# A batched LoRA and quantised-weight layer on one core: the order of the first stage, and where its small matrices are loaded

## Chip, cores and metric

One NeuronCore of a Trainium2 chip runs the whole program. The metric is the device time of one execution in microseconds (us), lower is better. The profile is one further execution, taken by the hardware profiler; its times are us from the start of its span.

## The reference

Eight batches of 512 rows of x (2048 columns) get a low-rank update chosen per batch, and the sum then goes through one linear layer whose weight is a stored matrix plus eight scaled integer matrices. All is float32.

```python
B_req, A_req = B[ids], A[ids]                        # ids: one of 64 adapters per batch, rank 16
x = x + einsum('bnr,bor->bno', einsum('bni,bri->bnr', x, B_req), A_req)
dW = einsum('i,ijk->jk', scale * wscale, wq) + dot(scale, zp)      # wq: 8 x 2048 x 2048 int32
db = einsum('i,ij->j', scale * bscale, bq) + dot(scale, zp)
out = x + einsum('bsi,oi->bso', x, weight + dW) + bias + db
```

## The kernel before

With V = I + weight + dW, the output is x V' + t G + bias, where t = x B' (16 columns per batch) and G = A' V' (16 rows per batch). V is built in the kernel; x and V are each held as two float16 parts of one scaled float32 value, and a product of them is three float16 products. Everything has the 2048 input features on the partitions, as 16 groups of 128.

**The first stage** builds the first half of V (1024 output features) and computes those outputs for the first two batches. Its units are:

- a *row*: 128 output features of V, `ROWS` = 8 rows. A row starts as 1 MB of `weight`; 16 *pieces* of wq (512 KB each, one half row of one adapter) are added to it by VectorE (`v_terms`, L897). Four slots hold pieces (`WQ_SLOTS`); SyncE loads a slot again when VectorE has used it. With the last piece the identity is added (L902). Then ScalarE sums absolute values (`v_abs`), VectorE makes a power-of-two scale (`v_scale`), ScalarE scales, TensorE transposes 16 blocks in four groups of four (`group`, L1195), ScalarE and VectorE write the two parts (`v_hi` L607, `v_lo` L877).
- a *block* of x: 128 rows of x, eight blocks (`FIRST`), treated alike (`x_abs`, `x_scale`, `x_scaled`, `x_turn`, `x_lo`). Its t follows (`t`), is split by VectorE into bfloat16 parts (`t_parts`, L929 to L942) and transposed.
- a *step*: two rows, that is 256 output features, four steps (`STEPS`). For each, TensorE computes G (`g`, L1213, 48 products) and VectorE splits it (`g_parts`, L948 to L956). ScalarE stores the parts to DRAM by six transfers (`store_g`, L350); POOL reads them back for two batches, together with three bias rows, into the stack `g_st` (`load_first_stacks`, L470).
- a *tile*: one block by one step, 32 tiles. TensorE does 48 products (L1280) into one of two accumulators and ends with one product of the stacks (L1289); the first tile of a step is ended only together with the second. ScalarE empties the accumulator (`evacuate`, L665), POOL multiplies by a row of inverse scales and stores (L477, L479).

A and B: eight adapters' matrices are loaded by SyncE after the first four pieces of wq are asked for; it first waits for the ids. B is scaled, transposed, split, written to DRAM and read back per batch by POOL (`load_bt`). A's absolute values are summed over the partitions by TensorE (`a_sum`, L1248), spread, and A is scaled and split.

What sets the order: one list, `first_steps`. Every step is given a place, counted in pieces (row r ends at 16(r+1)); the list is sorted by place, and each engine walks it and does the steps that are its own, in that order, waiting on semaphores. Only SyncE and POOL have orders of their own. The block after the first eight (`X_LAST_AT`) and the storing of the transposed blocks (`keep`) stand at its end.

After the first stage come loops over the other batches, which also build the second half of V (`group` again, for x blocks and rows, four transposes at a time between the products of a tile), and a last stage that forms pairs of blocks.

Of the kernel before, what the change touches and what calls it, by code (L numbers as in the profile page):

```python
# [19 lines left out]
def build_program(nc, x, ids, scale, wq, wscale, bq, bscale, zp, lora_a, lora_b, weight, bias, out):  # L20
# [8 lines left out]
    P = 128  # L29
    BATCHES, SEQ, D = x.shape  # L30
# [3 lines left out]
    KB = D // P  # L34
# [26 lines left out]
    a_v = lora_a.rearrange("n (k p) r -> n p k r", p=P)  # L61
# [10 lines left out]
    with ctx:  # L72
# [12 lines left out]
        a_nat = space[:, 0:D].rearrange("p (k c) -> p k c", k=KB)  # L85
# [19 lines left out]
        def eight(flat, n):  # L105
# [67 lines left out]
        ids_in, small_in, a_in, b_in, w_in = map(sem, ("ids_in", "small_in", "a_in", "b_in", "w_in"))  # L173
# [12 lines left out]
        g_done, g_free, g_ok, g_out = map(sem, ("g_done", "g_free", "g_ok", "g_out"))  # L186
        gs_first = sem("gs_first")
# [42 lines left out]
        place(0, B_STEPS + A_STEPS, 0)  # L230
# [110 lines left out]

        def group_view(bank):
            return bank[:].rearrange("p (m c) -> p m c", m=GROUP)

        def store_g(eng, piece, cols, parts):

            eng.wait_ge(g_ok, piece + 1)
            for row, part in enumerate(G_ROWS):
                r0 = row * RANK
                eng.dma_start(g_dram[:, r0:r0 + RANK, cols], parts[part]).then_inc(g_out, 16)  # L350
# [11 lines left out]
        def _(sp):  # L362
# [42 lines left out]
            for c in range(HALF // TILE):  # L405
                store_g(sp, STEPS + c, slice(HALF + c * TILE, HALF + (c + 1) * TILE),
                        half_parts(c))
            sp.wait_ge(g_out, 16 * G_STORES * (STEPS + HALF // TILE))
# [34 lines left out]
        def _(pool):  # L443

            pool.memset(ones[:], 1.0).then_inc(tile_done, 1)
# [6 lines left out]

            bt_flat = bt[:].rearrange("p k c -> p (k c)")
# [988 lines left out]
```

## Time and profile before

| | |
|---|---|
| time, median of 3 runs | 1670.09 us (1668.96 to 1670.96) |
| profiled execution | 1662.83 us, span 1661.3 us, mean granted TensorE clock 0.967 |
| busy share of the span | TensorE 90%, VectorE 60%, ScalarE 32%, GpSimd 20% |
| moved by DMA | 300.83 MB, mean 181 GB/s |
| first stage | up to 404.3 us of the span |

The stage that the change edits is about a quarter of the span, so shares over the span say little about it. The busy time of each engine in the stretches between the ends of two rows, and what ended the idle time before an instruction, are what to read.

### The profile page before, as it was taken

What the parts mean: (1) busy time and instruction counts of PE and PEld (TensorE: products, weight loads), DVE (VectorE), ACT (ScalarE), POOL (GpSimd) and SP (SyncE); (2) the same over time, 40 slices, a digit from 0 to 9 for tenths busy, and PEclk for the clock granted to TensorE, in tenths of its full rate; (3) what the DMA queues carried; (4) which work ended last, traced back from release to release, by engine and by line L of the source; (5) the groups of instructions that cost most, each with busy time, mean ns of one, the idle gap of its engine ahead of it and who ended that gap; (6) DMA issues with size and microseconds to landing.
All of it is one profiled execution on the core that took longest, in us unless ns stands there. A gap on an engine that the chain in (4) does not pass through costs nothing.

```text
span 1661.3 us, 23989 instructions
## 1 busy us (share of the span) xinstructions
PE 1494.4 (90%) x8946; PEld 835.4 (50%) x8946; DVE 1000.2 (60%) x1650; ACT 529.2 (32%) x824; POOL 329.9 (20%) x394
## 2 busy tenths in 40 slices
PE   0436889899999999999999999989999999999996
PEld 0425777787555545555455554434444444444442
DVE  2888887712677666776421223999656656666650
ACT  1545522322443444444422331222222222222220
POOL 0000111222112111121101212762212121222211
PEclk9857998999999999999999999999999999999998
DMA  9888888863888778887523333212222222222210
GB/s 213 299 304 301 282 314 313 274 250 116 301 313 282 266 256 306 312 286 274 190 103 122 111 122 114 98 64 69 98 95 83 80 92 78 83 91 101 97 64 26
DMA packets 108344, 300.83 MB, mean 181 GB/s; under 512 B 34795, under 2 KB 40637, under 8 KB 97122
## 3 DMA queue, kind: packets, MB, share of 16 engines
q1 hardware_dynamic: 77042, 190.10, 33.9%
q10 hardware_dynamic: 18032, 71.70, 11.5%
q0 software_dynamic: 13184, 37.86, 6.2%
q8 instruction: 56, 0.92, 0.2%
q14 instruction: 30, 0.25, 0.0%
HBM read 226.44 MB, written 73.18 MB: 180 GB/s over the span
## 4 chain that ended last, share of the span: by engine, by line
PE 54%; DMA 15%; DVE 15%; issue 7%; ACT 3%; DVEq 2%; ACTq 1%; SPq 1%; POOL 0%; POOLq 0%
PE tr L1369 18%; DMA wq_sb<-in_wq 14%; PE acc L1369 13%; PE acc L1296 12%; PE acc L1280 5%; DVE v_nat L897 4%; PE tr L1195 2%; PE g_ps L1213 2%; ACT xf L600 2%; DVEq L866 1%; DVE half L897 1%; DVE xf L1086 1%; PE tr L1375 1%; DVE xf L1084 1%; DVE vt L1098 1%
## 5 line engine op out<-in xcount | busy, mean ns | idle before, releaser
L1296 PE MATMUL acc<-vt,xt 128*128 128x512 f16 x2304 | 523.2, 379 | 0.0
L1296 PEld LDWEIGHTS acc<-vt,xt 128*128 128x128 f16 x2304 | 222.7, 98 | 234.6
L897 DVE SCALAR_TENSOR_TENSOR v_nat<-wq_sb,coef,v_nat 128x1024 f32<-128x1024 int32 x192 | 244.7, 1302 | 58.9 <-DMA wq_sb<-in_wq 57.3
L477 POOL TENSOR_TENSOR out_sb<-out_sb,v_inv 128x512 f32<-128x512 f32 (+1 forms) x88 | 93.9, 1067 | 608.8 <-ACT out_sb L665 608.6
L1369 PE MATMUL tr<-vt,wq_sb 128*128 128x512 f16 x672 | 151.5, 382 | 7.9 <-POOL vt L538 7.9
L564 POOL TENSOR_TENSOR xt<-xt,v_inv 128x512 f32<-128x512 f32 x56 | 70.7, 1263 | 398.4 <-ACT xt L817 397.8
L1369 PE MATMUL acc<-half,wq_sb 128*128 128x512 f16 x672 | 149.6, 379 | 0.0
L877 DVE TENSOR_TENSOR xt<-tr,xt 128x512 f16<-128x512 f32 x104 | 68.7, 687 | 113.7 <-ACT xt L607 113.7
L1280 PE MATMUL acc<-vt,half 128*128 128x256 f16 x1152 | 135.1, 280 | 0.5 <-ACT out_sb L665 0.5
L1280 PEld LDWEIGHTS acc<-vt,half 128*128 128x128 f16 x1152 | 115.2, 100 | 17.0 <-ACT out_sb L665 1.0
L665 ACT ACTIVATE out_sb<-acc,x_sc 128x512 f32<-128x512 f32 (+1 forms) x80 | 48.0, 600 | 222.0 <-PE acc L1301 130.6
L1369 PEld LDWEIGHTS tr<-vt,wq_sb 128*128 128x128 f16 x672 | 66.0, 98 | 89.1 <-issue 10.9
L1369 PEld LDWEIGHTS acc<-half,wq_sb 128*128 128x128 f16 x672 | 65.7, 98 | 79.4
L897 DVE SCALAR_TENSOR_TENSOR half<-wq_sb,coef,half 128x1024 f32<-128x1024 int32 x64 | 81.7, 1319 | 13.7 <-DMA wq_sb<-in_wq 13.6
L644 ACT ACTIVATE x_nat<-x_nat,x_sc 128x2048 f32<-128x2048 f32 x29 | 58.1, 2005 | 95.9 <-DVE x_sc L873 95.9
L607 ACT ACTIVATE xt<-tr 128x512 f16<-128x512 f32 x104 | 59.0, 597 | 88.2 <-PE tr L1195 88.2
L1296 PE MATMUL acc<-half,xt 128*128 128x512 f16 x384 | 84.2, 379 | 0.0
L1144 DVE TENSOR_TENSOR xf<-xf 128x512 f32<-128x512 f32 x56 | 84.0, 1538 | 0.0
L1369 PE MATMUL tr<-half,v_nat 128*128 128x512 f16 x336 | 74.8, 379 | 0.0
L1369 PE MATMUL acc<-vt,x_nat 128*128 128x512 f16 x336 | 74.8, 379 | 0.0
L1369 PE MATMUL tr<-vt,x_nat 128*128 128x512 f16 x336 | 74.8, 379 | 0.0
L1195 PE MATMUL tr<-ident,x_nat 128*128 128x128 f32 x464 | 70.4, 283 | 4.1 <-ACT x_nat L644 4.1
(177 smaller groups left out, 1788.7 us busy)
## 6 DMA issues: line engine op xcount, KB each, us to landing
wq_sb<-in_wq SPq DMA_DIRECT2D x256, 512.0 KB, 6.3
x_nat<-in_x ACTq DMA_DIRECT2D x29, 1024.0 KB, 7.4
xt_parts<-xt ACTq DMA_DIRECT2D x26, 1024.0 KB
wq_sb<-xt_parts SPq DMA_DIRECT2D x42, 512.0 KB, 4.0
out<-out_sb POOLq DMA_DIRECT2D x56, 256.0 KB, 2.9
out<-xt POOLq DMA_DIRECT2D x56, 256.0 KB, 2.8
v_nat<-in_weight SPq DMA_DIRECT2D x12, 1024.0 KB, 5.0
v_nat<-xt_parts SPq DMA_DIRECT2D x14, 512.0 KB, 4.1
```

The costliest lines, as they stand in the source:

```text
L477: pool.tensor_tensor(own, own, v_inv[:, cols], ALU.mult).then_inc(out_ready, 1)
L564: pool.tensor_tensor(own, own, v_inv[:, cols], ALU.mult).then_inc(pair_mult, 1)
L607: act.activation(dst, group_view(tr[bank]), ACT.Copy).then_inc(hi_done, 1)
L644: act.activation(place, place, ACT.Copy, scale=x_sc[:, scale_slot, 0:1]).then_inc(x_scaled, 1)
L665: act.activation(out_sb[:, parity, 0:size], acc[parity][:, 0:size], ACT.Copy, scale=inv).then_inc(acc_free, 1)
L877: dve.tensor_tensor(dst, group_view(tr[bank]), part_hi, ALU.subtract).then_inc(tr_free, 1)
L897: dve.scalar_tensor_tensor(dst, wq_sb[:, n % WQ_SLOTS, :], coef[:, 0, a:a + 1], dst, ALU.mult, ALU.add).then_inc(wq_used, 1)
L1144: dve.tensor_tensor(f_tile(2 + j), f_tile(2 + j), f_tile(j), ALU.subtract).then_inc(prep_step, 1)
L1195: last = pe.transpose(tr[bank][:, i * P:(i + 1) * P], src[:, k * P:(k + 1) * P], ident[:])
L1280: pe.matmul(bank, xt_first[q][:, px, k, :], vt0[:, pv, k, step * GP:(step + 1) * GP], start=(k == 0 and s == 0), stop=False)
L1296: pe.matmul(bank[:], xt[:, slot, px, k, :], vt[half][:, pv, k, col:col + TILE], start=(k == 0 and s == 0), stop=False)
L1369: last = pe.matmul(bank[:], x_part[:, px, k, :], v_part(pv, k), start=(start and k == 0 and s == 0), stop=False, skip_group_check=True)
```

## The change

1. **Contraction index.** The input feature at partition p in group k was k*128 + p and becomes p*16 + k. `group` therefore transposes every 16th column of its source instead of 128 neighbouring ones, wherever it is used, and A is loaded in rows of 16 neighbouring features (1 KB) instead of single ones (64 bytes).
2. **A and B** and the ids are loaded by POOL instead of SyncE, first all of B, then all of A.
3. **The bias column** (`b_col`) and the zero-point sum are made by VectorE at places 1.5 and 5.5 instead of ahead of the first piece; the first piece waits for two of the small loads instead of six.
4. **G's parts** are copied by POOL from SBUF to SBUF into the stack, twelve transfers a step behind two for the bias rows; the six stores to DRAM follow on POOL too. TensorE waits for each of the two batches' stacks by itself.
5. **New order.** x blocks every 6 pieces instead of 8; tiles every 3 instead of 4, each step's tiles not before 14 pieces past its second row; A's and B's steps earlier; other places changed by up to 3 pieces. POOL follows the same list.

```diff
-    a_v = lora_a.rearrange("n (k p) r -> n p k r", p=P)
+    a_v = lora_a.rearrange("n (p k) r -> n p (k r)", p=P)
...
-        a_nat = space[:, 0:D].rearrange("p (k c) -> p k c", k=KB)
+        a_raw = space[:, 0:D].rearrange("p (b e) -> p b e", b=BATCHES)
+        a_nat = space[:, 0:D].rearrange("p (b k r) -> p k b r", b=BATCHES, k=KB)
...
-        X_FIRST_AT, X_EVERY = 9, 8
+        X_FIRST_AT, X_EVERY = 9, 6
...
-        TILE_FIRST_AT, TILE_EVERY = 49, 4
-        B_STEPS = ((2, "b_abs"), (3.5, "b_scale"), (4, "b_turn"), (8, "b_lo"), (8.5, "b_out"))
-        A_STEPS = ((9.5, "a_abs"), (10, "a_sum"), (12.5, "a_scale"), (13, "a_spread"), (14.5, "a_scaled"),
-                   (16.5, "a_hi"), (20.5, "a_lo"), (22, "a_out"))
-        X_STEPS = ((0, "x_abs"), (2, "x_scale"), (2.5, "x_scaled"), (4.1, "x_turn"), (7.5, "x_lo"))
-        T_STEPS = ((7.8, "t"), (9.6, "t_parts"), (10.6, "tt"))
-        V_STEPS = ((0.5, "v_abs"), (3, "v_scale"), (3.1, "v_scaled"), (4.2, "v_turn"), (7.5, "v_lo"),
-                   (8, "v_spread"), (8.2, "v_rows"))
-        G_STEPS = ((8.9, "g"), (14, "g_parts"), (15, "g_store"))
-        TILE_STEPS = ((0, "tile"), (5, "evacuate"))
+        TILE_FIRST_AT, TILE_EVERY, TILE_AFTER_STEP = 48.5, 3, 14
+        BIAS_STEPS = ((1.5, "offsets"), (5.5, "bias_column"))
+        B_STEPS = ((2, "b_abs"), (3.5, "b_scale"), (4, "b_turn"), (8.5, "b_lo"), (9, "b_out"), (11.5, "b_load"))
+        A_STEPS = ((3, "a_abs"), (3.5, "a_sum"), (6, "a_scale"), (6.5, "a_spread"), (8, "a_scaled"), (10, "a_hi"), (14, "a_lo"), (15.5, "a_out"))
+        X_STEPS = ((0, "x_abs"), (1.8, "x_scale"), (2.25, "x_scaled"), (3.69, "x_turn"), (6.75, "x_lo"))
+        T_STEPS = ((7.05, "t"), (9.57, "t_parts"), (10.97, "tt"))
+        V_STEPS = ((0.5, "v_abs"), (3.5, "v_scale"), (3.6, "v_scaled"), (4.2, "v_turn"), (6.5, "v_lo"), (5.5, "v_spread"), (5.7, "v_rows"))
+        G_STEPS = ((8.9, "g"), (11, "g_parts"), (12.5, "stacks"))
+        TILE_STEPS = ((0, "tile"), (2.8, "evacuate"))
...
-        place(0, B_STEPS + A_STEPS, 0)
+        place(0, BIAS_STEPS + B_STEPS + A_STEPS, 0)
...
+        at = TILE_FIRST_AT
...
-            place(TILE_FIRST_AT + TILE_EVERY * n, TILE_STEPS, n)
+            if n % FIRST == 0:
+                at = max(at, 2 * (n // FIRST + 1) * PIECES + TILE_AFTER_STEP)
+            place(at, TILE_STEPS, n)
+            at += TILE_EVERY
...
-            sp.dma_start(ids_sb[:], ids.rearrange("(a b) -> a b", a=1)).then_inc(ids_in, 16)
-            sp.wait_ge(ids_in, 16)
-            for b in range(BATCHES):
-                n = sp.value_load(ids_sb[0:1, b:b + 1], min_val=0, max_val=lora_a.shape[0] - 1)
-                sp.dma_start(b_nat[b * RANK:(b + 1) * RANK, :],
-                             lora_b[bass.ds(n, 1)].rearrange("n r i -> (n r) i")).then_inc(b_in, 16)
-                sp.dma_start(a_nat[:, :, b * RANK:(b + 1) * RANK],
-                             a_v[bass.ds(n, 1)].rearrange("n p k r -> (n p) k r")).then_inc(a_in, 16)
...
+            pool.dma_start(ids_sb[:], ids.rearrange("(a b) -> a b", a=1)).then_inc(ids_in, 16)
...
+            pool.wait_ge(ids_in, 16)
+            adapters = [pool.value_load(ids_sb[0:1, b:b + 1], min_val=0, max_val=lora_a.shape[0] - 1)
+                        for b in range(BATCHES)]
+            for b, n in enumerate(adapters):
+                pool.dma_start(b_nat[b * RANK:(b + 1) * RANK, :],
+                               lora_b[bass.ds(n, 1)].rearrange("n r i -> (n r) i")).then_inc(b_in, 16)
+            for b, n in enumerate(adapters):
+                pool.dma_start(a_raw[:, b, :],
+                               a_v[bass.ds(n, 1)].rearrange("n p e -> (n p) e")).then_inc(a_in, 16)
...
-            pool.wait_ge(bt_out, 16)
-            load_bt(0)
-            pool.wait_ge(t_done, PER_BATCH)
-            load_bt(1)
...
-                pool.wait_ge(g_out, 16 * G_STORES * (step + 1))
...
-                    pool.dma_start(g_st[0:6 * RANK, to], g_dram[b, :, cols]).then_inc(gs_first, 16)
-                    pool.dma_start(g_st[6 * RANK:STACK, to], gb_dram[:, cols]).then_inc(gs_first, 16)
+                    pool.dma_start(g_st[6 * RANK:STACK, to], gb_dram[:, cols]).then_inc(gs_first[b], 16)
+                pool.wait_ge(g_ok, step + 1)
+                for b in range(FB):
+                    to = slice(b * HALF + step * GP, b * HALF + (step + 1) * GP)
+                    for row, part in enumerate(G_ROWS):
+                        pool.dma_start(g_st[row * RANK:(row + 1) * RANK, to],
+                                       g_p[b * RANK:(b + 1) * RANK, part, :]).then_inc(gs_first[b], 16)
+                store_g(pool, step, cols, [g_p[:, n] for n in range(3)], g_first_out)
...
-            load_first_stacks(0)
-            for n in range(STEPS * FIRST):
-                step, q = first_tile(n)
-                if n == PER_BATCH:
+            for kind, i in first_steps:
+                if kind == "b_load":
+                    pool.wait_ge(bt_out, 16)
+                    load_bt(0)
+                elif kind == "x_lo" and i == PER_BATCH:
+                    pool.wait_ge(t_done, PER_BATCH)
+                    load_bt(1)
+                elif kind == "keep" and i == 0:
...
-                if q == FIRST - 2 and step < STEPS - 1:
-                    load_first_stacks(step + 1)
-                cols = slice(step * GP, (step + 1) * GP)
-                store_tile(out_v[q, :, cols], n, n % 2, cols)
+                elif kind == "stacks":
+                    load_first_stacks(i)
+                elif kind == "evacuate":
+                    step, q = first_tile(i)
+                    cols = slice(step * GP, (step + 1) * GP)
+                    store_tile(out_v[q, :, cols], i, i % 2, cols)
...
-            for i, src in enumerate((scale, wscale, bscale)):
+            def load_scale(i, src, done):
...
-                              ).then_inc(small_in, 16)
+                              ).then_inc(done, 16)
+            load_scale(0, scale, scale_in)
+            load_scale(1, wscale, scale_in)
+            load_scale(2, bscale, small_in)
...
-                elif kind == "g_store":
-                    store_g(act, i, slice(i * GP, (i + 1) * GP), [g_p[:, n] for n in range(3)])
...
-            dve.wait_ge(small_in, 16 * 6)
-            dve.tensor_copy(small[:, 3, :], zp_i[:])
-            dve.tensor_copy(bq_f, bq_i).then_inc(bq_ok, 1)
+            dve.wait_ge(scale_in, 16 * 2)
...
+            def offsets():
+                dve.wait_ge(small_in, 16 * 4)
+                dve.tensor_copy(bq_f, bq_i).then_inc(bq_ok, 1)
+                dve.tensor_copy(small[:, 3, :], zp_i[:])
+                dve.tensor_tensor(coef[:, 1, :], small[:, 0, :], small[:, 2, :], ALU.mult)
+                dve.drain()
+                dve.tensor_tensor(zprod[:], small[:, 0, :], small[:, 3, :], ALU.mult)
+                dve.drain()
+                dve.tensor_reduce(c0[:], zprod[:], AX.X, ALU.add)
+            def bias_column():
+                dve.wait_ge(bqt_ok, 1)
+                dve.tensor_scalar(b_col[:], bias_ps, c0[:], None, ALU.add)
+                for a in range(ADAPTERS):
+                    dve.drain()
+                    dve.scalar_tensor_tensor(b_col[:], bq_ps[:, a * KB:(a + 1) * KB], coef[:, 1, a:a + 1], b_col[:],
+                                             ALU.mult, ALU.add)
...
-                if kind == "b_scale":
+                if kind == "offsets":
+                    offsets()
+                elif kind == "bias_column":
+                    bias_column()
+                elif kind == "b_scale":
...
-                        dve.wait_ge(g_out, 16 * G_STORES * i)
+                        dve.wait_ge(g_first_out, 16 * G_STORES * i)
+                        for b in range(FB):
+                            dve.wait_ge(gs_first[b], 16 * (G_STORES + 1) * i)
...
+                by_tile = src[:].rearrange("p (c k) -> p k c", k=KB)
...
-                    k = m * GROUP + i
-                    last = pe.transpose(tr[bank][:, i * P:(i + 1) * P], src[:, k * P:(k + 1) * P], ident[:])
+                    last = pe.transpose(tr[bank][:, i * P:(i + 1) * P], by_tile[:, m * GROUP + i, :], ident[:])
...
-                        if block_q == 0:
-                            pe.wait_ge(gs_first, 16 * 2 * FB * (step + 1))
+                        if block_q % PER_BATCH == 0:
+                            pe.wait_ge(gs_first[block_q // PER_BATCH], 16 * (G_STORES + 1) * (step + 1))
...
```

## Rows read from the trace of the kernel before

**Rows 1.** Busy us (and instructions) of each engine in stretches, granted clock, DMA share, GB/s.
```profile
18.00:36.00 18.00, 0.00 (x0) 0.00 (x0) 4.06 (x4) 0.00 (x0) 0.00 (x0) 1.00 0.96 107
...
65.70:108.40 42.70, 15.85 (x126) 13.98 (x124) 36.93 (x71) 24.48 (x35) 0.00 (x0) 0.64 0.86 309
108.40:146.80 38.40, 18.76 (x165) 15.31 (x165) 32.70 (x67) 20.38 (x31) 0.55 (x1) 0.64 0.79 290
146.80:185.20 38.40, 28.09 (x284) 24.47 (x285) 34.57 (x74) 18.53 (x29) 4.98 (x8) 0.87 0.85 292
185.20:225.10 39.90, 33.05 (x314) 28.34 (x312) 33.00 (x61) 16.74 (x29) 5.60 (x9) 0.87 0.84 316
225.10:261.80 36.70, 31.90 (x264) 27.05 (x262) 26.47 (x39) 9.50 (x17) 8.56 (x14) 0.91 0.84 292
261.80:293.90 32.10, 29.52 (x254) 25.66 (x252) 24.41 (x34) 8.86 (x15) 4.41 (x6) 0.95 0.84 293
293.90:328.30 34.40, 29.91 (x258) 26.71 (x256) 28.00 (x38) 9.18 (x15) 8.97 (x14) 0.95 0.81 282
328.30:404.30 76.00, 72.82 (x661) 64.69 (x660) 9.96 (x31) 18.80 (x32) 17.06 (x28) 1.00 0.50 187
...
560.00:700.00 140.00, 134.53 (x849) 70.75 (x848) 96.31 (x180) 59.49 (x90) 23.24 (x27) 1.00 0.81 290
```

**Rows 2.** Chain of waits, first stage: start, length, what.
```profile
14.37 0.47 SPq L385
...
188.68 9.02 DMA x_nat<-in_x
```

**Rows 3.** Timeline of the start: start, length, engine, instruction, idle before.
```profile
14.65 2.39 DVE L977 SCALAR_TENSOR_TENSOR b_col<-g_ps,coef,b_col 128x16 f32<-128x16 f32 x8
...
34.66 8.92 SPq L370 DMA_DIRECT2D wq_sb<-in_wq  x6
...
51.05 1.90 ACT L699 ACTIVATE half<-half 128x2048 f32<-128x2048 f32 x1
53.00 6.99 PE L1248 MATMUL misc<-ones,half 128*128 128x1 f32 x32 [7.07 <-ACT half L699]
```

**Rows 4.** DMA issues up to 17.3 us: count, KB each, median us to landing.
```profile
half<-in_lora_a SPq DMA_DIRECT2D x1, 128.0 KB, 5.8
...
small<-in_scale ACTq DMA_DIRECT2D x1, 4.0 KB, 5.5
```

**Rows 5.** POOL's issues of L470: ns min/median/max, then us to landing.
```profile
L470 POOL DMA_DIRECT2D g_st<-g_stack x8: 524/526/531, 163.1 to 360.6; - x8
...
DMA to landing us min/median/max: 2.1/3.3/7.0
```

**Rows 6.** Timeline of TensorE: loads of transposes at either clock, a tile.
```profile
80.31 3.27 PEld L1195 LDWEIGHTS tr<-ident,v_nat 128*128 128x128 f32 x16 [3.25 <-ACT v_nat L616]
...
334.80 1.73 PEld L1195 LDWEIGHTS tr<-ident,half 128*128 128x128 f32 x16 [2.42 <-ACT half L616]
...
388.39 5.40 PE L1280 MATMUL acc<-vt,half 128*128 128x256 f16 x48
```

**Rows 7.** Timeline of VectorE: B's split, t parts, scales, pieces, a row's split.
```profile
45.61 2.48 DVE L991 TENSOR_TENSOR half<-tr,half 128x512 f16<-128x512 f32 x4
...
75.31 0.17 DVE L929 COPY t_lo<-misc 128x16 f32<-128x16 f32 x1
...
76.76 0.15 DVE L906 TENSOR_TENSOR tot<-sums 128x1 f32<-128x1 f32 x1
...
79.29 0.15 DVE L881 TENSOR_TENSOR tot<-sums 128x1 f32<-128x1 f32 x1
...
80.48 2.48 DVE L897 SCALAR_TENSOR_TENSOR half<-wq_sb,coef,half 128x1024 f32<-128x1024 int32 x2
...
87.47 2.48 DVE L877 TENSOR_TENSOR vt<-tr,vt 128x512 f16<-128x512 f32 x4
```

**Rows 8.** Who VectorE waited for in row 5: us, times, longest.
```profile
DVE tot L906 <- ACT xf L600: 2.8, 1, 2.8
```

More of the change, by code:

```diff
@@ L170, in build_program @@
         bq_ps, bias_ps, abc_ps = g_ps[:, 0:128], g_ps[:, 128:144], g_ps[:, 256:384]
-        ids_in, small_in, a_in, b_in, w_in = map(sem, ("ids_in", "small_in", "a_in", "b_in", "w_in"))
+        ids_in, scale_in, small_in, a_in, b_in, w_in = map(
+            sem, ("ids_in", "scale_in", "small_in", "a_in", "b_in", "w_in"))
         x_in, x_in_other = map(sem, ("x_in", "x_in_other"))
@@ L185, in build_program @@
         t_done, t_split, tt_done, tt_ok = map(sem, ("t_done", "t_split", "tt_done", "tt_ok"))
-        g_done, g_free, g_ok, g_out = map(sem, ("g_done", "g_free", "g_ok", "g_out"))
-        gs_first = sem("gs_first")
+        g_done, g_free, g_ok, g_out, g_first_out = map(
+            sem, ("g_done", "g_free", "g_ok", "g_out", "g_first_out"))
+        gs_first = [sem("gs_first0"), sem("gs_first1")]
         gs_in = [sem(f"gs_in{c}") for c in range(OUTS // TILE)]
@@ L340, in build_program, with by_batch, store_g @@
         block = ctx.enter_context(nc.Block())
+        def by_batch(v):
+            return v.rearrange("p k (b r) -> p k b r", b=BATCHES)
         def group_view(bank):
             return bank[:].rearrange("p (m c) -> p m c", m=GROUP)
-        def store_g(eng, piece, cols, parts):
+        def store_g(eng, piece, cols, parts, stored):
             eng.wait_ge(g_ok, piece + 1)
@@ L349, in store_g @@
                 r0 = row * RANK
-                eng.dma_start(g_dram[:, r0:r0 + RANK, cols], parts[part]).then_inc(g_out, 16)
+                eng.dma_start(g_dram[:, r0:r0 + RANK, cols], parts[part]).then_inc(stored, 16)
         def half_parts(c):
@@ L406, in _ @@
                 store_g(sp, STEPS + c, slice(HALF + c * TILE, HALF + (c + 1) * TILE),
-                        half_parts(c))
-            sp.wait_ge(g_out, 16 * G_STORES * (STEPS + HALF // TILE))
+                        half_parts(c), g_out)
+            sp.wait_ge(g_out, 16 * G_STORES * (HALF // TILE))
             for slot in range(2):
@@ L960, in _ @@
             dve.memset(bits[:], 0.0).then_inc(acc_free, ACC_BANKS)
-            dve.wait_ge(small_in, 16 * 6)
-            dve.tensor_copy(small[:, 3, :], zp_i[:])
-            dve.tensor_copy(bq_f, bq_i).then_inc(bq_ok, 1)
+            dve.wait_ge(scale_in, 16 * 2)
             dve.tensor_tensor(coef[:, 0, :], small[:, 0, :], small[:, 1, :], ALU.mult)
-            dve.tensor_tensor(coef[:, 1, :], small[:, 0, :], small[:, 2, :], ALU.mult)
             dve.drain()
-            dve.tensor_tensor(zprod[:], small[:, 0, :], small[:, 3, :], ALU.mult)
-            dve.drain()
-            dve.tensor_reduce(c0[:], zprod[:], AX.X, ALU.add)
-            dve.drain()
-            dve.wait_ge(bqt_ok, 1)
-            dve.tensor_scalar(b_col[:], bias_ps, c0[:], None, ALU.add)
-            for a in range(ADAPTERS):
-                dve.drain()
-                dve.scalar_tensor_tensor(b_col[:], bq_ps[:, a * KB:(a + 1) * KB], coef[:, 1, a:a + 1], b_col[:],
-                                         ALU.mult, ALU.add)
-            dve.drain()
+            def offsets():
[3 more added lines that the diff above has]
+                dve.tensor_tensor(coef[:, 1, :], small[:, 0, :], small[:, 2, :], ALU.mult)
+                dve.drain()
+                dve.tensor_tensor(zprod[:], small[:, 0, :], small[:, 3, :], ALU.mult)
[8 more added lines that the diff above has]
+                                             ALU.mult, ALU.add)
             for kind, i in first_steps:
                 g = first_group.get((kind.split("_")[0] + "_turn", i))
-                if kind == "b_scale":
+                if kind == "offsets":
[3 more added lines that the diff above has]
+                elif kind == "b_scale":
                     dve.wait_ge(b_abs, 1)
@@ L1002, in _ @@
                     dve.wait_ge(a_bc, 1)
-                    spread = abc_ps.rearrange("p (k c) -> p k c", k=1).to_broadcast([P, KB, P])
+                    spread = abc_ps.rearrange("p (k b r) -> p k b r", k=1, b=BATCHES).to_broadcast([P, KB, BATCHES, RANK])
                     dve.tensor_tensor(a_nat, a_nat, spread, ALU.mult).then_inc(a_scaled, 1)
```

10 lines of the change are left out of this document (5 added, 5 removed).

## The prediction, on record before the change was run

> **What bounds the kernel now.** I read the page first, then the chain of waits over the first stage, then busy time by stretch, cut where the last piece of each weight row is added, then single steps in the timeline. The change edits the first stage alone, with one exception: `group`, whose transposes run on in the loops over the batches.
>
> The stretches [rows 1] give the first stage three regimes. At the start little is computed: from 18 to 36 us the DMA engines are 0.96 busy and yet move 107 GB/s, and VectorE works 4.1 of 18 us. In that time SyncE issues A's and B's loads, having waited until 14.4 us for the ids [rows 2], and asks for the next pieces of wq only from 34.7 us on [rows 3]. From 65.7 to 225.1 us (rows 1 to 4) VectorE is busy 137.2 of 159.4 us: it sets the pace, and late loads add a little. In rows 5 to 7, where hardly any x work is left, it is busy 24.4 to 28.0 us of 32.1 to 36.7: there the four slots of wq set the pace. From 328.3 us, when the last piece is added, to 404.3 us, when the loop over the batches takes over, TensorE is busy 72.8 of 76.0 us: eleven tiles are still to do. So three things are to be priced: when row 0 ends, the pace of the rows, and that tail.
>
> **Start: row 0 ends at 56.0 instead of 65.7 us (-9.7).** The ids leave SyncE's queue, where they lay behind 3 MB of weight and wq. Put first on POOL's, they should take what the first small load took, 5.5 us [rows 4], and be there at 6.5. Eight register loads at 0.47, SyncE's price [rows 2], end at 10.3. Sixteen issues at 0.53, what POOL's issues took [rows 5], end at 18.8. A's last load lands 5.8 later, as A's first one did among the wq loads [rows 4]: 24.6; I keep that although A's rows now come as 1 KB and no longer as 64 bytes. Then A's path: absolute values 1.9 and sums 7.0 [rows 3] to 33.5; B's transposes, which now stand between A's sums and A's spread, 3.3 at the low clock [rows 6] to 36.8; an allowance of 1 for the spread, and the scaling at 2.5, as a split of VectorE [rows 7], to 40.3. Behind it VectorE has four pairs of pieces (10.0), B's and A's splits (5.0) and one scale of x (1.2): 56. The bias column, 2.4 us [rows 3], moves from ahead of the first piece into VectorE's wait for A's sums and costs nothing; without that cover it would be the 2.4. The bounds: with no wait at all row 0 holds some 35 us of VectorE's work behind first pieces at about 10, so 45; and 65.7, if A comes as late as now.
>
> **Rows 1 to 3: 128.7 instead of 119.5 us (+9.2).** The x blocks come every 6 pieces instead of 8, so eight blocks' work falls into three rows instead of four. VectorE's prices [rows 7]: a pair of pieces 2.5, so a row with its identity 20.3; a split of four banks 2.5 (taken for G's and A's too); the scale of x 1.2; `t_parts` 1.45; the scale of a row 2.5. By the new order row 1 holds three x blocks' splits, scales and t parts, one row's scale and split: 40.8. Row 2: three splits, three scales, two t parts, a row's two steps and G's split: 41.8. Row 3: two splits, one scale, three t parts, a row's two steps: 35.9; and a wait for x7, which is loaded once x6 is transposed and needed a few pieces later. That load took 9.0 us [rows 2]; with four passes of ScalarE around it, at 1.9 like A's, that is 16.6 against 13.9 of VectorE's other work: 2.7. Sum 121.2. The same prices give 146.2 for rows 1 to 4 of before, which took 159.4: 3.3 more per row. With more VectorE work in a row the loads get further ahead, so I take 2.5 per row: 128.7. Bounds: 121 and 131.
>
> **Rows 4 to 7: 134 instead of 143.1 us (-9.1).** They become what rows 5 to 7 are now, paced by the slots: 36.7, 32.1 and 34.4. In row 5 VectorE waited 2.8 for absolute sums [rows 8] that ScalarE took up only when it had issued G's six stores; these move to POOL, so 33.9. The mean, 33.5, times four is 134; bounds 128 (four times 32.1) and 138 (no stores in the way after all). The last piece is thus added at 318.7 instead of 328.3.
>
> **Tail: 62 instead of 76.0 us (-14).** By the new order tile 23 stands ahead of row 7's transposes, and only 24 to 31 are left behind them: three tiles at 5.4 [rows 6] go, 16. In exchange G's product loses the tile that covered its wait for row 7's split; of that split's 2.5 some 2 show. The three tiles must find room earlier, and ScalarE has to pass the end of row 6 before it may empty tile 16. From there to row 7's scaled values lie 33.5, less some 3 for the sums, plus the 6.5 from 328.3 to 334.8: 37 us, for six tiles (32), row 6's transposes (2) and tile 19's wait for row 6's scale. They just fit; bounds 60 and 76.
>
> G's copies stay off the path: 2.5 for the split, then six issues for the first batch (3.2) and a landing of 3.3 [rows 5], 9.0 in all, against two tiles (10.8) that run before the first stack product. No row shows a copy from SBUF to SBUF. Below stands 2.1, the fastest landing of the stacks now; above, two landings and six more issues, some 10, the way through DRAM as it is. I take 3.3, because the same rows go to the same place. All twenty issues of a step take POOL 10.6 us; what is queued behind them is the multiplication of tile 24, not due before 10.8.
>
> **The strided transposes: 0.** `group` now takes every 16th column. The rows name the moving operand first, and that is the identity, so the data is the stationary one. Loading it takes 108 ns at the full clock (1.73 us for 16) and 204 at the low one [rows 6]; no row shows a load with a step. Below stands 0; above I put twice the price at the full clock. The nearest row is B's split on VectorE, which reads in short runs with steps and takes the same 2.48 us as a contiguous one [rows 7]; so 0, with some doubt, since its runs are of 16 elements.
>
> **Sum.** -9.7 + 9.2 - 9.1 - 14.0 = -23.6 us. The profiled execution took 1662.83 us (span 1661.3) and would become 1639.2; the median of the runs shown is 1670.09, 7.3 above it, so the forecast is 1646.5 us. Less than 0.2% (3.3 us) a measurement of this kernel can hardly tell from no change.
>
> **Rivals.**
> *Strided loads cost (the slow side).* After the first stage the loops transpose 23 x blocks and eight rows, 496 loads in 124 groups of four, between products that keep TensorE busy 134.5 of 140 us [rows 1]: nothing hides there. Were a load 216 ns, the first of a group would hide under the product before it and three would add 108 each: 0.32 us a group, 40 us, and 3.5 for the 32 loads in the tail. Net +19.9: 1690 us. It decides from 58 ns more per load (23.6 us over 404 exposed loads). For it: at a step of 64 bytes no two elements are neighbours. Against it: no stepped access in this stage is slower than a contiguous one.
> The Trainium skill's page "SBUF — State Buffer", section "Specifications (TRN2)", speaks for this rival: lines are of 16 bytes, and full bandwidth wants two hits or more in each. By that rule every element would open a new line and the time would be this rival's; no row here shows TensorE reading so.
> *The rows give the start back.* If rows 1 to 7 lose what row 0 gains, or A on POOL comes as late as now, so that the change does not do what it says, the last piece stays near 328 and only the tail is left: 1656. For it: rows 1 to 3 get denser, and the wait for x7. Against it: the slots are free from the first pieces on.
> *G's copies are slow.* At 10 us instead of 3.3 the first stack product of the last step waits 5: 1651 to 1652; if the middle steps wait as well and tile 23 comes late, up to 1661.
> *Nothing.* Both of these: 1664 to 1670.
>
> **How the numbers follow.** Forecast 0.52, strided loads 0.22, rows 0.13, copies 0.07, nothing 0.06. The likeliest case's own range is 1630 to 1662, from the bounds of its four terms, not all at once. Cases of both signs hold most of the chance, so the range runs from 1628 to 1692 and takes the strided loads in. Faster 0.70 (forecast, rows and most of the copies), same 0.08, slower 0.22.
>
> **What would show it.** Right: row 0's identity added near 56 us and no stretch with a full DMA share at 107 GB/s; rows 1 to 3 at 40 to 44 us with VectorE nearly always busy, rows 4 to 7 near 33; the last piece near 319; eight tiles after it and the loop's first product near 381; sixteen transposes in the tail still in 2 us. Wrong: those in 3.5 us, and longer product loops; rows 4 to 7 still near 38; TensorE waiting for G's copies in the tail; VectorE idle in rows 1 and 2, waiting for ScalarE.

## The result, and the profile after

| | before | after |
|---|---|---|
| median of 7 runs each | 1670.09 us | 1659.50 us (1655.44 to 1667.63) |
| ratio, 95% interval | | 0.9952 (0.9929 to 0.9974) |
| profiled execution, span | 1661.3 us | 1656.3 us |
| row 0 ends | 66.0 us | 68.2 us |
| last piece added | 328.6 us | 331.4 us |
| first product of the loops | 405.3 us | 395.6 us |

The change makes the kernel faster by 0.5%: some 8 us by the ratio, 10.6 between the medians. The forecast was 1.4%, 23.6 us (1646.5 us, range 1628 to 1692). The spans of the profiled executions differ by 5.0. The times of rows here are those at which the addition of the identity ends, 0.3 us behind its start, which the prediction went by.

Busy time by stretch of the changed kernel, cut where each row's identity is added; it answers to [rows 1]. Columns: stretch, us, then busy us (and instructions) of TensorE, its loads, VectorE, ScalarE, GpSimd; granted clock, DMA share, GB/s.
```profile
18.00:36.00 18.00, 0.00 (x0) 0.00 (x0) 1.25 (x6) 2.30 (x4) 4.47 (x9) 1.00 0.98 218
36.00:68.20 32.20, 14.36 (x66) 13.87 (x66) 25.11 (x41) 15.32 (x17) 0.54 (x1) 0.79 0.71 235
68.20:112.40 44.20, 17.26 (x163) 16.07 (x164) 35.99 (x78) 25.79 (x39) 0.00 (x0) 0.63 0.87 309
112.40:154.00 41.60, 20.40 (x211) 17.88 (x210) 38.10 (x84) 24.31 (x38) 8.84 (x18) 0.66 0.82 284
154.00:197.40 43.40, 37.20 (x359) 33.28 (x358) 34.57 (x75) 19.47 (x32) 7.85 (x12) 0.87 0.81 285
197.40:232.00 34.60, 34.14 (x309) 30.21 (x307) 26.48 (x39) 8.77 (x16) 11.72 (x20) 1.00 0.82 285
232.00:266.70 34.70, 29.07 (x246) 25.73 (x246) 24.98 (x35) 9.88 (x17) 15.06 (x21) 0.95 0.92 313
266.70:298.70 32.00, 26.71 (x210) 22.77 (x209) 26.08 (x38) 8.21 (x13) 9.38 (x17) 0.84 0.85 299
298.70:331.40 32.70, 30.40 (x275) 26.82 (x274) 26.18 (x33) 9.65 (x17) 14.10 (x21) 1.00 0.89 299
331.40:395.60 64.20, 60.78 (x578) 54.24 (x576) 9.66 (x30) 17.57 (x31) 21.80 (x39) 1.00 0.59 216
```
Rows 1 to 3 take 129.2 us and rows 4 to 7 134.0, where 128.7 and 134 were forecast; the tail, from the last piece to the loops, takes 64.2 (forecast 62). Of the 18.6 us that the profiled executions miss of the forecast, 11.9 lie in the first 68 us, 4.7 in the loops and the other 2 in rows 1 to 3 and the tail.

The chain that ended last, over the start (start, length, what); it answers to [rows 2]:
```profile
1.55 6.76 DMA ids_sb<-in_ids
...
22.35 14.13 DMA half<-in_lora_a
36.50 1.92 ACT half L721
38.47 6.98 PE misc L1277 x32
45.45 3.52 PE tr L1224 x16
```
A's last load is issued at 22.4 us and lands 14.1 later; what follows it takes what was forecast. VectorE's waits over the first 68 us (instruction waiting, for whom; us, times, longest):
```profile
DVE tot L1012 <- ACT xf L618: 17.5, 1, 17.5
DVE coef L983 <- DMA small<-in_wscale: 8.0, 1, 8.0
DVE sums L1024 <- PE misc L1277: 4.9, 1, 4.9
```
It stands 17.5 us for B's absolute sums and 4.9 for A's, and pieces lie behind both in its list: the fifth and sixth had landed at 22.5 and 28.9 us, B was there at 32.0. From 36 to 54 us the DMA share is then only 0.55 (176 GB/s), against 0.94 before: SyncE issues nothing from 38.8 to 48.2, as no slot of wq comes free.

TensorE in the tail (start, length, engine, line, idle before it and for whom); it answers to [rows 6]:
```profile
338.70 1.88 PEld L1224 LDWEIGHTS tr<-ident,half 128*128 128x128 f32 x16
...
342.66 5.40 PE L1242 MATMUL g_ps<-vt,half 128*128 128x256 f16 x48 [1.52 <-ACT b_row L646]
347.90 10.64 PE L1309 MATMUL acc<-vt,xt 128*128 128x256 f16 x96
359.98 0.39 PE L1318 MATMUL acc<-g_st,t_t 99*128 99x256 bf16 x2 [1.44 <-DMA g_st<-xf]
```
The tail has the order that was forecast, with eight tiles, but for two short waits, 1.5 and 1.4 us.

### The profile page after: what moved, and what is told of

It is laid out like the page before. It is cut to its first block, busy times and chain, and to the rows that moved or that the text cites. A ratio compares the mean times of both kernels' runs of the same rounds, so it can differ in the third digit from the quotient of the medians.

```text
span 1656.3 us, 24031 instructions
## 1 busy us (share of the span) xinstructions
PE 1492.8 (90%) x8946; PEld 843.0 (51%) x8946; DVE 1000.1 (60%) x1650; ACT 529.4 (32%) x824; POOL 379.3 (23%) x475
## 4 chain that ended last, share of the span: by engine, by line
PE 55%; DMA 15%; DVE 14%; issue 7%; ACT 4%; DVEq 3%; ACTq 1%; POOL 1%; POOLq 0%; SPq 0%
PE tr L1398 18%; PE acc L1398 13%; PE acc L1325 13%; DMA wq_sb<-in_wq 11%; PE acc L1309 4%; DVE v_nat L917 3%; PE tr L1224 3%; ACT xf L618 2%; PE g_ps L1242 2%; DVEq L886 2%; DMA x_nat<-in_x 1%; DVE xf L1115 1%; DVE half L917 1%; DMA g_st<-bias_stack 1%; DMA half<-in_lora_a 1%
## 5 line engine op out<-in xcount | busy, mean ns | idle before, releaser
L489 POOL TENSOR_TENSOR out_sb<-out_sb,v_inv 128x512 f32<-128x512 f32 (+1 forms) x88 | 100.7, 1145 | 625.7 <-ACT out_sb L683 625.7
L1309 PE MATMUL acc<-vt,half 128*128 128x256 f16 x1152 | 129.7, 273 | 1.4 <-ACT out_sb L683 1.4
L1398 PEld LDWEIGHTS acc<-half,wq_sb 128*128 128x128 f16 x672 | 65.7, 98 | 79.4
L1224 PE MATMUL tr<-ident,x_nat 128*128 128x128 f32 x464 | 72.8, 289 | 20.9 <-ACT x_nat L662 18.9
L1224 PEld LDWEIGHTS tr<-ident,x_nat 128*128 128x128 f32 x464 | 70.3, 194 | 35.3 <-ACT x_nat L662 19.3
L618 ACT ACTIVATE xf<-x_nat 128x1024 bf16<-128x1024 f32 x58 | 61.3, 1057 | 44.4 <-DMA x_nat<-in_x 32.7
L1398 PE MATMUL acc<-vt,x_nat 128*128 128x512 f16 x336 | 74.8, 379 | 0.0
```

What stands on the lines that cost most here:

```text
L489: pool.tensor_tensor(own, own, v_inv[:, cols], ALU.mult).then_inc(out_ready, 1)
L618: s = act.activation(junk, src[:, h * PIECE:(h + 1) * PIECE], ACT.Abs, bias=c0[:] if done is v_abs else 0.0, accum_out=sums[:, col + h:col ...
L1224: last = pe.transpose(tr[bank][:, i * P:(i + 1) * P], by_tile[:, m * GROUP + i, :], ident[:])
L1309: pe.matmul(bank, xt_first[q][:, px, k, :], vt0[:, pv, k, step * GP:(step + 1) * GP], start=(k == 0 and s == 0), stop=False)
L1398: last = pe.matmul(bank[:], x_part[:, px, k, :], v_part(pv, k), start=(start and k == 0 and s == 0), stop=False, skip_group_check=True)
```

## The experiments

Medians are of one group of runs on one chip each, ratios are to the kernel before in the same group. "Row 0" and "last piece" stand for the ends of row 0 and row 7, "loops" for the start of the loops' first product; these come from one profiled execution each. The changed kernel, 7 and 11, whose starts are all but the same, end row 0 at 68.2, 67.7 and 68.5. The ratio of the changed kernel is 0.9952 (0.9929 to 0.9974): by the medians 1, 2, 5, 6 and 12 can't be told from it, and what is said of them rests on the profile. "..." stands for lines or parts of lines left out.

**1. B on every eighth partition.**
```diff
-                pool.dma_start(b_nat[b * RANK:(b + 1) * RANK, :],
+                pool.dma_start(b_nat[b::BATCHES, :],
...
```
The inverse of B's scales is brought into the order of G's rows by two small transfers.

> The changed kernel, but each of B's eight loads fills every eighth partition instead of 16 neighbouring ones; same bytes, same number of loads, same issuing engine, same place. The inverse of B's scales is brought back into the order of G's rows by two small transfers. Theory 1 (a load that fills 16 neighbouring partitions is slow, and A lies behind eight of them): from 18 to 30 us the DMA engines move 300 GB/s or more instead of 170, B has landed by 26 instead of 32, A by 30 instead of 36.5, row 0's identity is added near 61.5 instead of 67.9, and the whole is 4 to 7 us less than the changed kernel. Theory 2 (A and B wait because 5 MB of weight, wq and x were issued before them and wq goes on beside them): A still lands at 36 to 37, row 0 at 68, the whole within 2 us of the changed kernel.

Measured: B's loads land 8.7 us after their issue (median), not 11.2; B is there at 28.1 instead of 32.0, A at 32.5 instead of 36.5; row 0 ends at 64.2. But the last piece comes at 331.9 and the loops at 396.8; 1660.48 us, ratio 0.9937 (0.9911 to 0.9964). Theory 1 has a part, 4 us of the 12 that A is late, and rows 1 to 3 give them back (135.3 us).

**2. A's loads ahead of B's.**
```diff
+            for b, n in enumerate(adapters):
+                pool.dma_start(a_raw[:, b, :], ...
             for b, n in enumerate(adapters):
                 pool.dma_start(b_nat[b * RANK:(b + 1) * RANK, :],
...
-            for b, n in enumerate(adapters):
-                pool.dma_start(a_raw[:, b, :], ...
```


> The changed kernel with A's eight loads issued ahead of B's. Theory 1: A, which fills all 128 partitions, lands some 6 us after its last issue, near 24; B takes its 12 to 14 us behind it and lands near 36. As B's transposes stand ahead of A's spread on TensorE, row 0 gains nothing: 66 to 71. Theory 2: whichever goes second lands 14 us after its issue, and the first one no earlier than B does now: A at 30 to 32, B at 36.

Measured: A's loads land in 7.4 us (median), B's in 10.6, B is there at 33.7; row 0 ends at 67.7; 1659.85 us, ratio 0.9925 (0.9896 to 0.9955). As theory 1 had it: the order in the queue moves A, not row 0.

**3. The changed kernel with the old index.**
```diff
-    a_v = lora_a.rearrange("n (p k) r -> n p (k r)", p=P)
+    a_v = lora_a.rearrange("n (k p) r -> n p k r", p=P)
...
-    last = pe.transpose(tr[bank][...], by_tile[:, m * GROUP + i, :], ident[:])
+    last = pe.transpose(tr[bank][...], src[:, k * P:(k + 1) * P], ident[:])
...
```


> The changed kernel with the contraction index of the kernel before: A comes in rows of 64 bytes, and transposes read neighbouring columns. Theory 1 alone (B's loads are what is slow): A lands within 2 us of the 36.5 of the changed kernel, and row 0 ends within 2 of 67.9. Theory 3 (A's 64-byte rows are slow as well; the stretch of 107 GB/s before was half A's): A lands 7 to 9 us later, near 44, row 0 ends near 76, the whole 5 to 9 us more. In the loops over the batches: if the strided transposes cost as the loads of 117 against 108 ns say, this kernel is 1 us less there; if they cost more, up to 5 us less.

Measured: A lands at 47.7, 11 later, row 0 ends at 79.4, the loops begin at 410.4; 1671.55 us, ratio 1.0010 (0.9987 to 1.0033). Theory 3 holds in kind, and short rows cost more than it said, 11 us by themselves. Without the index the rest of the change is worth nothing.

**4. The kernel before with the new index alone.** The edit of 3, the other way round, on the kernel before.

> The kernel before with the new contraction index alone; B and A still from SyncE in pairs. Theory 1 alone: the pairs still go every 2.4 us, A has landed near 37 and row 0 ends near 65, the whole within 2 us of the kernel before. Theory 3: a pair takes 1.2 to 1.5 us, A lands near 28 to 30, row 0 ends 56 to 59, and the whole is 5 to 9 us less than the kernel before.

Measured: pairs every 1.54 us, B there at 31.4, row 0 at 59.2, loops at 400.5; 1662.30 us, ratio 0.9956 (0.9937 to 0.9975), what the whole change gives. Theory 3 again, with a row 0 that ends 9 us sooner than the changed kernel's.

**5. As 1, the scales put in order by a product.**
```diff
+                    pe.matmul(binv_ps, order[:], b_sc[:, 1:2], start=True, stop=True).then_inc(b_order, 1)
...
```
(`order` is the identity with its columns in the new order; B's loads as in 1.)

> The changed kernel with B's loads filling every eighth partition, as in the first run, but the inverse of B's scales is put into the order of G's rows by a product of TensorE with a permuted identity, not by two transfers of 512 bytes. Theory 1 (B's 16 neighbouring partitions cost row 0 some 4 us, and in the first run those two transfers, 128 pieces of 4 bytes each, held the DMA engines at 25 GB/s for 8 us and ate the gain): row 0 ends near 64, rows 1 to 3 take 129 and not 135, the last piece is added near 327.5, the loops begin near 392, and the whole is 3 to 5 us less than the changed kernel. Rival (the rows give back whatever the start gains): row 0 at 64, but the last piece at 331 to 332 again.

Measured: row 0 at 64.5, last piece at 331.1, loops at 396.2; the profiled span is 0.6 less than that of 1. The rival holds: the start is given back without the small transfers too. In row 1 VectorE waits 8.2 us for wq (8.3 in 1, 5.3 in the changed kernel). The median, 1654.91, ratio 0.9923 (0.9894 to 0.9952), overlaps that of 1.

**6. A's steps at their old places.** B's split moves by half a piece as well.
```diff
-        A_STEPS = ((3, "a_abs"), (3.5, "a_sum"), (6, "a_scale"), (6.5, "a_spread"), (8, "a_scaled"), ...
+        A_STEPS = ((9.5, "a_abs"), (10, "a_sum"), (12.5, "a_scale"), (13, "a_spread"), (14.5, "a_scaled"), ...
```


> The changed kernel with B's and A's steps at their places of the kernel before (A's from place 9.5 on instead of 3); everything else as changed. Theory 4 (with A at places 3 to 8 VectorE, which goes through its list in order, stands still for A while pieces lie ready): row 0 ends at 58 to 61, like the kernel before with the new index (59.2), instead of 67.9; A's scaling and split, 4.6, and the wait for its sums then fall into row 1, so that the last piece is added at 326 to 330. Rival (A's landing itself sets row 0, wherever its steps stand): row 0 at 66 to 68.

Measured: row 0 at 61.0, last piece at 327.1, loops at 392.2; 1655.98 us, ratio 0.9932 (0.9905 to 0.9958). Theory 4 holds for A: its early places cost row 0 7 us and the stage 3.4. VectorE still waits 16.9 us for B, whose places were left.

**7. The old order for everything but B and A.**
```diff
-        X_FIRST_AT, X_EVERY = 9, 6
+        X_FIRST_AT, X_EVERY = 9, 8
-        TILE_FIRST_AT, TILE_EVERY, TILE_AFTER_STEP = 48.5, 3, 14
+        TILE_FIRST_AT, TILE_EVERY, TILE_AFTER_STEP = 49, 4, 0
```
(X, T, V, G and TILE steps also as before.)

> The changed kernel with the order of the kernel before for x blocks, weight rows, G and tiles; B's and A's steps, their loads, the index, the bias column and G's copies as changed. Theory 5 (the order moves work from rows 4 to 7 into rows 1 to 3 and shortens the tail; G's copies do nothing for it): rows 1 to 3 take 118 to 123 instead of 129.2, rows 4 to 7 140 to 144 instead of 134.0, and the tail from the last piece to the loops 75 to 78 instead of 64.2; the loops begin at 403 to 408. Rival (G's copies and not the order give the tail): the tail is 64 to 67.

Measured: rows 1 to 3 123.1, rows 4 to 7 136.7, tail 76.8, loops at 404.4; 1671.55 us, ratio 1.0022 (1.0002 to 1.0041). G's copies do not shorten the tail without the new order, and 9 us of the stage go with it. Rows 4 to 7 came 3 us below the 140 to 144 that were expected: VectorE's waits for sums from ScalarE, 1.6, 2.8 and 2.3 us in rows 4, 5 and 7 of the kernel before, are gone with the old order too.

**8. A first, B spread, and an order that keeps VectorE at the pieces.** Edits of 2 and 5, and:
```diff
+        BIAS_STEPS = ((1.5, "offsets"), (2.5, "bias_column"))
+        B_STEPS = ((3.8, "b_abs"), (6.5, "b_scale"), (8.7, "b_turn"), (10.4, "b_lo"), ...
+        A_STEPS = ((3.35, "a_abs"), (3.7, "a_sum"), (8.5, "a_scale"), (8.6, "a_spread"), (10.2, "a_scaled"), ...
+        X_FIRST_STEPS = ((1, "x_abs"), (2.6, "x_scale"), (3.3, "x_scaled"), (3.4, "x_turn"), (6.3, "x_lo"))
...
```


> The changed kernel with A's loads ahead of B's, B's on every eighth partition (scales put in order by the product), the first x block scaled and turned at the very start, where VectorE and ScalarE wait, the bias column right behind the zero-point sum, and B's and A's scales asked for only behind the fourth pair of pieces. Theories 1 and 4 together: A has landed near 25 and B near 28, VectorE waits for neither longer than 3 us, row 0 ends at 48 to 54, the loops begin at 376 to 384, and the whole is 8 to 16 us less than the changed kernel. Rival (the rows give the start back, because the DMA engines or the four slots set their pace): row 0 at 48 to 56, but the loops begin at 390 or later.

Measured: 1641.90 us, ratio 0.9844 (0.9812 to 0.9876), the lowest of all; row 0 at 54.6 (0.6 over what was expected), rows 1 to 3 127.2, rows 4 to 7 129.8, loops at 376.7. VectorE's longest wait for B is 4.2. The first two 18-us stretches after 18 us (columns as above):
```profile
18.00:36.00 18.00, 10.67 (x48) 10.18 (x48) 9.60 (x20) 7.64 (x10) 4.41 (x9) 1.00 1.03 331
36.00:54.00 18.00, 4.53 (x20) 4.13 (x20) 15.68 (x25) 9.64 (x12) 0.00 (x0) 0.92 0.83 292
```
From 18 to 54 us 11.2 MB are moved (18 times 0.331 and 0.292), against 7.1 in the changed kernel (0.218 and 0.176) and 7.6 before [rows 1 and the 314 GB/s of its next 18 us]. Here the rows don't give the start back: the bytes themselves came sooner.

**9. As 8, B on neighbouring partitions.**

> The eighth run's kernel, but B's loads fill 16 neighbouring partitions again and its scales need no new order: A ahead of B, the new places of the first x block, of the bias column and of B's and A's scales remain. Theory 4 alone (it is the order, which keeps VectorE at the pieces and so the slots and the DMA engines going, that gained 18 us): row 0 ends within 2 us of 54.6, the loops begin within 3 of 376.7. Rival (B's spread is needed for it): B lands 3 to 6 us later, VectorE waits that much longer for it, row 0 ends at 57 to 60, the loops begin at 380 to 383.

Measured: B is there at 38.6 instead of 34.8, row 0 at 58.4, loops at 382.4; 1643.79 us, ratio 0.9878 (0.9850 to 0.9906). The rival by the profile, 4 to 6 us; the intervals of the two ratios overlap. A first and the new places hold most of the gain; which of the places moved counts most was not tried.

**10. As 8, the second x block's load later.**
```diff
                     x_to_scale(i, i % FIRST, x_places[i])
+                    if i == 0:
+                        load_first_x(1)
...
```


> The eighth run's kernel with the second x block's load issued only when the first has been scaled (near 21 instead of 5 us), and B's and A's scales asked for one more pair of pieces later. Theory 4: pieces of wq land earlier in its place, VectorE waits for wq 2 instead of 4.7 us and no more for B, row 0 ends at 49 to 53, the loops begin at 372 to 375. Rival (the rows behind give it back): row 0 earlier, but the loops begin at 376 to 379.

Measured: a miss. VectorE waits 10.3 us for wq instead of 4.7, row 0 ends at 56.6, the loops begin at 380.7; 1645.74 us, ratio 0.9897 (0.9865 to 0.9929). B's and A's scales moved too, so which edit did it is open.

**11. G's parts through DRAM.**
```diff
-                        pool.dma_start(g_st[row * RANK:(row + 1) * RANK, to],
-                                       g_p[b * RANK:(b + 1) * RANK, part, :]).then_inc(gs_first[b], 16)
+                pool.wait_ge(g_first_out, 16 * G_STORES * (step + 1))
+                    pool.dma_start(g_st[0:6 * RANK, to], g_dram[b, :, cols]).then_inc(gs_first[b], 16)
...
```


> The changed kernel with G's parts sent to DRAM first and loaded into the stack from there, all by GpSimd: six stores, a wait for them, then two loads a step in place of twelve copies. If the copies from SBUF to SBUF are worth nothing: the stores' issues 3.2, their landing 2.5, two issues and a landing of 3.3 make some 10 against 9.5 now, TensorE waits 1 to 3 in the tail, the tail is 64 to 66, the whole within 3 us of the changed kernel. If they are what shortened the tail: 68 to 76.

Measured: 1676.03 us, ratio 1.0074 (1.0047 to 1.0101); last piece at 337.0, tail 74.8. What TensorE waits for from 140 us to the end of the stage, first this kernel, then the changed one:
```profile
PE acc L1314 <- DMA g_st<-g_stack: 20.0, 3, 7.4
```
```profile
PE acc L1318 <- DMA g_st<-xf: 3.5, 2, 2.1
```
In the last step the stores' issues end at 363.6 and GpSimd stands 7.9 us for their landing; from the first issue to the stack's product it is 13.6 us, with the copies 9.2. The copies are needed by the new order: by 7 and 11, neither shortens the tail alone.

**12. The bias column ahead of the first piece.**
```diff
-        BIAS_STEPS = ((1.5, "offsets"), (5.5, "bias_column"))
+        BIAS_STEPS = ((-2, "offsets"), (-1, "bias_column"))
...
```


> The changed kernel with the zero-point sum and the bias column ahead of the first piece, as before the change. If VectorE's wait for B hides it at either place, as the prediction had it for A's sums: row 0 ends at 67 to 69, the whole within 2 us of the changed kernel. Rival (the first pieces come 7 us later, and with them the slots of wq and its next loads): row 0 at 70 to 74.

Measured: neither. Row 0 ends *earlier*, at 63.9, the loops begin at 392.5; 1653.84 us, ratio 0.9932 (0.9906 to 0.9959). B is there at 25.0 instead of 32.0. The first pieces are added at 17.6 and not 9.5, so wq's fifth to eighth pieces are asked for at 18.9 to 22.5 instead of 10.8 to 17.0, all of them behind B's last issue.

**13. wq's fifth piece asked for when A has landed.**
```diff
+                    if isinstance(r, int) and r == 0 and n == 4:
+                        sp.wait_ge(a_in, 16 * BATCHES)
```


> The changed kernel, but SyncE asks for wq's fifth piece only when A has landed. Theory 6 (the landing time of B and A is made by the wq loads that run beside them on the same DMA engines): B lands at 24 to 26 instead of 32 and A at 29 to 32 instead of 36.5; VectorE then waits for the fifth piece near 33 to 36 instead of for B; row 0 ends at 63 to 68. Rival (only B's 16 neighbouring partitions make the landing time): B at 30 to 32, A at 35 to 37, row 0 at 70 or later.

Measured: B there at 25.0, A at 27.6; row 0 at 59.3, loops at 387.9; 1650.48 us, ratio 0.9914 (0.9884 to 0.9944); of all single edits of the changed kernel its loops begin soonest. DMA issues of the first 40 us (count, KB each, median us to landing), this kernel and the changed one:
```profile
wq_sb<-in_wq SPq DMA_DIRECT2D x11, 512.0 KB, 5.9
half<-in_lora_b POOLq DMA_DIRECT2D x8, 128.0 KB, 6.6
half<-in_lora_a POOLq DMA_DIRECT2D x8, 128.0 KB, 5.8
```
```profile
wq_sb<-in_wq SPq DMA_DIRECT2D x10, 512.0 KB, 9.8
half<-in_lora_b POOLq DMA_DIRECT2D x8, 128.0 KB, 11.2
half<-in_lora_a POOLq DMA_DIRECT2D x8, 128.0 KB, 14.0
```
With wq held A lands in 5.8 us (median), which is what the prediction took.

**14. As 8, wq's seventh piece held until A has landed.** The wait of 13, at `n == 6`.

> The eighth run's kernel, with wq's seventh piece asked for only when A has landed. Theory 6: A lands at 23 to 25 instead of 26.5 and B at 29 to 32 instead of 34.8; but the pieces behind the sixth come later, so row 0 ends at 53 to 57 as before, the loops begin at 375 to 380 and the whole is within 3 us. If A's arrival were what counts: row 0 at 50 to 52, the loops at 371 to 374.

Measured: A there at 25.4, B at 29.6, VectorE waits 6.9 for the seventh piece, row 0 at 53.8, loops at 377.7; 1644.52 us, ratio 0.9878 (0.9841 to 0.9915). As theory 6 had it; nothing is gained beyond 8.

## Why the prediction missed, by its own steps

**Start, -9.7 forecast, +2.2 measured: the step that failed.** Its own terms add up to 56.5, not 56.0, which is the least of it. The chain behind A's landing was right: 15.7 us from landing to scaling were forecast and 15.2 measured (36.5 to 51.7), then 16.2 to the end of the row against 16.2. What comes ahead of it was not. The ids took 6.8 us instead of 5.5, so they were there 1.8 later; the value loads ended at 13.1, not 10.3, and A's issues at 22.9, not 18.8. And from its issue the last landing took 14.1, not 5.8. The 5.8 was read from a load that had no later wq loads beside it [rows 4]; on GpSimd A's load shares the DMA engines with the wq loads that SyncE, freed from its wait, now issues. Experiment 13 takes those away and gets 5.8 and a row 0 of 59.3; 12 does half of it by accident. B's 16 neighbouring partitions add 4 (experiments 1 and 9). The forecast also gave A's 1 KB rows nothing of the start: by experiments 3 and 4 they are worth 11 us of row 0 in the changed kernel and 7 in the kernel before, which with them alone is as fast as with the whole change.

By the Trainium skill's page "SBUF — State Buffer", section "Door 1: The DMA port swizzle (why `[64,N]` ≈ `[32,N]`)", DMA bandwidth goes by how many of SBUF's 16 ports the partitions reach; by its map 16 neighbouring partitions reach four and every eighth partition reaches eight. The traces agree in direction, with 8.7 against 11.2 us in experiment 1 and 9.9 against 12.3 in 8 and 9.

**The step under it.** The prediction took A's scaling as what holds VectorE and priced no wait for B. VectorE goes through its list in order: it stood 17.5 us for B, the last 11.9 of them with at least one piece landed, and then 4.9 for A's sums ahead of pieces that could have gone. Experiment 6 puts A back (row 0 at 61.0); 8 puts both scales behind the fourth pair, among other edits (54.6).

**The bias column, 0.** It did not cost 0: made late, it lets the first pieces go 8 us sooner, and the wq loads that they release delay B. Experiment 12 prices this at 4.3 us in row 0 and 3.1 in the stage, in one profiled execution.

**Rows 1 to 3 and rows 4 to 7.** 129.2 and 134.0 for 128.7 and 134; VectorE's wait for x7's sums in row 3 was 2.4, forecast 2.7. The reasons hold only in part: with the old order (experiment 7) rows 1 to 3 shrink by 6.1, but rows 4 to 7 grow by 2.7 and are still 6.4 below the kernel before. The forecast gave the move of G's stores from ScalarE 2.8 of its 9.1, for row 5 alone; the waits for ScalarE's sums that are gone come to 6.7 in rows 4, 5 and 7. That the 134 was met is in part luck.

**Tail, -14 forecast, -12.5 measured (76.7 to 64.2).** Right in kind. The last of the first batch's copies of G landed 6.7 us after its issue and not 3.3; TensorE saw 1.4 of it. Their other side was priced too low: 10 was taken for the way through DRAM, and it is 13.6, with 20 us of waits from 140 us to the end of the stage (experiment 11).

**Strided transposes, 0.** Small, but not 0. All transposes of the loops (line of the transposes alone; us, TensorE, loads), first the kernel before, then the changed one:
```profile
405.30:1115.00 709.70, 75.03 (x496) 61.16 (x496) 1.00 0.59 209
```
```profile
395.60:1115.00 719.40, 76.77 (x496) 73.58 (x496) 1.00 0.58 206
```
A load takes 148 instead of 123 ns (73.58 and 61.16 over 496), 12.4 us in all; the transposes themselves take TensorE 1.7 us more. At the full clock sixteen loads take 1.88 us instead of 1.73 [rows 6]. By the Trainium skill's page "SBUF — State Buffer", section "Specifications (TRN2)", lines have 16 bytes and fewer than two hits in a line cost bandwidth. The rows agree in direction, with a load that takes a fifth longer where the rival took a factor of two.

**The loops, 0 forecast, +4.7.** 1.7 are the transposes' own time on TensorE; the rest stays open. From the loops' first product to the end of the span the thirteen kernels with the changed kernel's loops take 1256.8 us (experiment 11) to 1266.8 (8), the changed one 1260.7; the two that transpose neighbouring columns take 1256.0 (before) and 1257.1 (experiment 3). Some us for the transposes would fit that, the rival's 40 do not. TensorE's waits up to 1130 us are 24.7 us in all against 21.9 before; they are 22.8 in experiment 4, 23.3 in 3 and 29.3 in 8. Why they vary was not tried.

**The rivals.** What came nearest was the one given 0.13, that A on GpSimd comes as late as now: 1656 forecast, with the last piece near 328; it was 1659.5 and 331.4. Its other half, that rows give a gain of the start back, is what experiments 1 and 5 show.

## What to carry to other kernels

A load that is moved to an idle queue doesn't arrive sooner if what it was queued behind now runs beside it on the same DMA engines: price its landing from a load with that neighbour, and if it must come first, hold the other queue back, one wait on SyncE here (experiment 13; in the order of 8 the same wait gained nothing). On an engine that works a list in order, a step that waits for a late load belongs behind all the work that is ready, above all where that work frees the slots of the next loads. Look at bytes moved by a given time: a start that is only reordered is given back by the rows behind it, one that moves more bytes is not. The kernels with the new order and the copies, by what they moved in the first 68 us (68 times the mean GB/s of that stretch):

| experiment | changed | 2 | 1 | 5 | 12 | 6 | 13 | 9 | 10 | 8 | 14 |
|---|---|---|---|---|---|---|---|---|---|---|---|
| MB by 68 us | 17.1 | 17.2 | 17.3 | 18.0 | 18.1 | 19.2 | 19.9 | 20.7 | 21.4 | 22.4 | 22.5 |
| last piece, us | 331.4 | 329.5 | 331.9 | 331.1 | 325.6 | 327.1 | 321.1 | 315.0 | 315.0 | 311.6 | 313.3 |

The two go together closely, though not exactly; the end of row 0 alone misleads, as in 1 and 5.

## What the runs showed of the hardware

While a transfer of 512 bytes in pieces of 4 was in flight, the first of the two by which experiment 1 brings the scales into order, all other transfers nearly stood still. GpSimd issues it at 61.6 us and it lands 7.2 later. Three stretches of experiment 1, columns as above:
```profile
58.00:62.00 4.00, 2.71 (x13) 2.71 (x14) 4.00 (x4) 2.44 (x3) 0.89 (x2) 1.00 0.94 346
62.00:66.00 4.00, 0.97 (x5) 0.57 (x3) 3.97 (x7) 3.44 (x6) 0.19 (x1) 1.00 1.37 189
66.00:70.00 4.00, 1.00 (x32) 0.94 (x32) 3.66 (x9) 2.56 (x6) 0.62 (x1) 1.00 0.57 25
```
From 66 to 70 us 25 GB/s are moved, where experiment 5, which does the same with a product, moves 267. The second transfer, which reads the pieces back, is in flight from 69.2 to 76.7 us without such a loss: 341 GB/s from 70 to 74.

A copy from SBUF to SBUF took 4.4 us to land (1.6 to 7.8, 48 of them), more than the 2.1 to 7.0 with a median of 3.3 of the loads that it replaced [rows 5]; the way through DRAM still took longer, 13.6 us against 9.2 (experiment 11).
